# Two pairs of steps turned into one bank and divided together in an attention stage

## The edit

Two pairs are transposed into one bank of 512 columns by four transposes in one take of the ring; `plan` issues this after every second pair. One reciprocal of 32 sums and one product of 256 values then do the division. `CTX` is laid out with the pair of pairs ahead of the half of the tokens, and `b_turn` takes its two halves from there. The number of transposes and the copies to `YC` stay.

```diff
@@ plan
-            if o == "v":
-                out.extend(("back", k) for k in pairs)
-                divided.extend(pairs)
+            if o == "v" and len(pairs) == 2:
+                out.append(("back", pairs[0] // 2))
+                divided.append(pairs[0] // 2)
                 pairs.clear()
@@ tiles
-        CTX = sb("CTX", [P, 2, 2, 256], F32, behind)
+        CTX = sb("CTX", [P, 2, 2, 2, 128], F32, behind)
-        RC = ab("RC", [P, 2, 8], F32)
+        RC = ab("RC", [P, 32], F32)
@@ TensorE
                 elif what == "back":
-                    e.wait_ge(ev, i + 1)
+                    e.wait_ge(ev, 2 * i + 2)
                     e.wait_ge(d_cf, 16)
-                    half_turn(s, YC[:, i % 2, :], identf)
+                    c = take(s)
+                    for m in range(2):
+                        for T in range(2):
+                            at = 256 * T + 128 * m
+                            t = eng.transpose(bank(c, at, at + 128), YC[:, m, 128 * T:128 * T + 128], identf)
+                    t.then_inc(full[c], 1)
                 elif what == "b_turn":
-                    for k in range(4):
-                        read(e, ("back", 4 * (i // 2) + k))
-                    half_turn(s, CTX[:, i // 2 % 2, i % 2, :], identf)
+                    for k in range(2):
+                        read(e, ("back", 2 * (i // 2) + k))
+                    c = take(s)
+                    for k in range(2):
+                        t = eng.transpose(bank(c, 128 * k, 128 * k + 128), CTX[:, i // 2 % 2, k, i % 2, :], identf)
+                    t.then_inc(full[c], 1)
@@ ScalarE, weighed
-                    made(e, ("back", h - 2))
+                    made(e, ("back", h // 2 - 1))
@@ VectorE, divide
-                b, a = k // 4, k % 4
+                b, a = k // 2, k % 2
                 c = use["back", k][0]
-                src = bank(c, 0, 256).rearrange("p (t h x) -> p t h x", t=2, x=16)
+                src = bank(c).rearrange("p (h x) -> p h x", x=16)
                 made(e, ("back", k))
                 read(e, ("back", k - 1))
-                eng.reciprocal(RC[:, :, :], src[:, :, :, 8]).then_inc(sums, 1)
+                eng.reciprocal(RC[:, :], src[:, :, 8]).then_inc(sums, 1)
                 made(e, ("b_turn", 2 * b - 3))
                 e.wait_ge(sums, k + 1)
-                eng.tensor_tensor(CTX[:, b % 2, :, 64 * a:64 * a + 64].rearrange("p t (h d) -> p t h d", d=8), src[:, :, :, 0:8],
-                                  RC[:, :, :].unsqueeze(3).broadcast_to([P, 2, 8, 8]), ALU.mult).then_inc(free[c], 1)
+                eng.tensor_tensor(CTX[:, b % 2, a, :, :].rearrange("p t (h d) -> p (t h) d", d=8), src[:, :, 0:8],
+                                  RC[:, :].unsqueeze(2).broadcast_to([P, 32, 8]), ALU.mult).then_inc(free[c], 1)
```

## The program it belongs to

```python
attn = jax.nn.softmax(scores, axis=-1)
ctx = jnp.einsum('bkgts,bksd->bkgtd', attn, v)
ctx = ctx.reshape(b, N_HEADS, T, hd).transpose(0, 2, 1, 3).reshape(b, T, d)
return ctx @ Wo + b_out
...
x = x + _layernorm(_L0_attn_ref(_layernorm(x, axis=-1), ...), axis=-1)
x = x + _layernorm(_L0_ffn_ref(_layernorm(x, axis=-1), ...), axis=-1)
```

## The kernel as it stood

| What | Value |
|---|---|
| Median of 3 runs | 661.83 us (661.36 to 662.26) |
| The profiled execution: its own time, its span | 665.16 us, 663.4 us |
| Busy over the span: TensorE, VectorE, ScalarE, GpSimd | 633.0, 530.1, 419.4, 321.5 us |
| First and last reciprocal of `divide` | 61.5 us, 250.7 us |
| 150 to 200 us, busy: TensorE, VectorE, ScalarE, GpSimd | 48.91, 46.10, 42.23, 33.47 us |
| 200 to 250 us, busy: TensorE, VectorE, ScalarE, GpSimd | 44.39, 32.30, 39.77, 34.09 us |
| Granted clock of TensorE in all of these stretches | 1.00 |

### One profiled run, no edit

The page is one execution under the profiler, slowest core; times in us unless marked ns, Lnnn a source line. Parts: engine busy times, 40 slices in busy tenths (PEclk is TensorE's granted clock), DMA queues, the critical chain, the costliest instruction groups (busy, mean ns, idle before and its releaser), DMA issues.

```text
span 663.4 us, 15279 instructions
## 1 busy us (share of the span) xinstructions
PE 633.0 (95%) x5914; PEld 514.1 (77%) x5914; DVE 530.1 (80%) x1055; ACT 419.4 (63%) x786; POOL 321.5 (48%) x516
## 2 busy tenths in 40 slices
PE   8987899999999979999989999999999999999995
PEld 6754455655556547888879999999999999888884
DVE  5799999999998733579768888888887888558886
ACT  2446788888887875542257777777877787422222
POOL 3235567767667662100365454545454430078763
PEclk9999999999999999999999999999999999999999
DMA  3864434545640000000375786777776864032211
GB/s 99 168 147 77 84 83 97 110 110 135 124 74 19 13 12 14 17 0 2 119 265 205 246 282 219 260 241 250 239 271 223 265 222 151 25 95 81 88 56 63
DMA packets 79670, 87.09 MB, mean 131 GB/s; under 512 B 54352, under 2 KB 69072, under 8 KB 79600
## 3 DMA queue, kind: packets, MB, share of 16 engines
q0 software_dynamic: 11872, 54.53, 25.0%
q1 hardware_dynamic: 67312, 31.08, 19.5%
q10 hardware_dynamic: 416, 0.52, 0.2%
HBM read 63.83 MB, written 9.31 MB: 110 GB/s over the span
## 4 chain that ended last, share of the span: by engine, by line
PE 79%; DVE 11%; issue 4%; ACT 3%; POOL 2%; another core or an unknown queue 1%; DMA 0%; POOLq 0%; DVEq 0%; ACTq 0%
PE PS L547 75%; DVE NM L1052 3%; DVE NM L1048 2%; PE PS L558 2%; PE PS L754 1%; ACT PF L901 1%; POOL PF L1470 1%; ACT WH L856 1%; DVE X L1317 1%; PE PS L702 1%; DVE RR L1013 0%; POOL RS L1413 0%; DVE HF L1257 0%; DMA QT<-NMT 0%
## 5 line engine op out<-in xcount | busy, mean ns | idle before, releaser
L1257 DVE TENSOR_TENSOR HF<-SS,PS 128x256 f32<-128x256 f32 (+2 forms) x141 | 68.6, 486 | 73.5 <-PE PS L547 34.3
L1336 DVE TENSOR_TENSOR WL<-RAW,WH 128x768 fp32r<-128x768 f32 x125 | 118.3, 957 | 4.4 <-ACT WH L856 3.5
L947 ACT ACTIVATE SS<-PS 128x256 f32<-128x256 f32 (+2 forms) x141 | 61.9, 439 | 83.9 <-PE PS L547 64.2
L1470 POOL TENSOR_SCALAR_AFFINE_SELECT PF<-PF 128x512 f32<-128x512 f32 x128 | 83.1, 673 | 54.3 <-ACT PF L901 54.3
L547 PE MATMUL PS<-WH,HH 128*128 128x256 f32 x355 | 103.5, 292 | 2.6 <-DVE HL L1350 1.5
L856 ACT ACTIVATE HH<-HF 128x256 fp32r<-128x256 f32 (+1 forms) x120 | 58.1, 484 | 72.5 <-DVE HF L1257 61.3
L856 ACT ACTIVATE WH<-RAW 128x768 fp32r<-128x768 f32 x125 | 103.4, 841 | 0.0
L901 ACT ACTIVATE PF<-PS 128x1536 f32<-128x1536 f32 x64 | 92.8, 1450 | 15.3 <-PE PS L547 13.6
L547 PE MATMUL PS<-WL,HH 128*128 128x256 f32 x355 | 100.3, 282 | 0.0
L547 PE MATMUL PS<-WH,HL 128*128 128x256 f32 x355 | 100.3, 282 | 0.0
L547 PE MATMUL PS<-XGL,WH 128*128 128x256 f32 x320 | 90.5, 283 | 0.0
(11 more groups left out here) (206 smaller groups left out, 1464.0 us busy)
## 6 DMA issues: line engine op xcount, KB each, us to landing
ys<-YO SPq DMA_DIRECT2D x16, 256.0 KB
RAW<-in_wsh SPq DMA_DIRECT2D x4, 768.0 KB, 5.0
XT<-in_xt SPq DMA_DIRECT2D x8, 256.0 KB, 3.3
X<-in_x SPq DMA_DIRECT2D x8, 256.0 KB, 3.4
xn<-YY SPq DMA_DIRECT2D x16, 128.0 KB, 1.7
out<-X SPq DMA_DIRECT2D x15, 128.0 KB
ys<-YO SPq DMA_DIRECT2D x7, 128.0 KB
RAW<-in_wsh SPq DMA_DIRECT2D x2, 384.0 KB, 4.9
```

The lines of the kernel that those rows point to most:

```text
L947: eng.activation(ss, both(i, bank(b))[0], ACT.Silu).then_inc(free[b] if dense(i) else silu, 1)
L1257: eng.tensor_tensor(hf, ss, both(c, bank(b))[1], ALU.mult).then_inc(free[b], 1)
L1336: eng.tensor_tensor(WL[q % 2][:, c], RAW[raw_of(q)][:, c], WH[q % 2][:, c].bitcast(F32), ALU.subtract).then_inc(w_lo, 1)
L1470: eng.affine_select(out=o, in_=o, pattern=[[0, 4], [1, 128]], base=0, channel_multiplier=-1, compare_op=ALU.is_ge, fill=0.0).then_inc(zero ...
```

## On the chip

New time over old: 0.9974, so close to no change.

| | Before | After |
|---|---|---|
| Median, 9 runs each | 661.64 us | 659.83 us |
| Ratio, 95% interval | | 0.9974 (0.9966 to 0.9983) |
| Profiled execution, span | 663.4 us | 658.2 us |

The kernel became 1.8 us faster. The two profiled spans differ by 5.2 us, but most of that isn't the change. The profiled execution of before was simply a long one. Inside attention, from the exponential of step 1 to that of step 63, before took 195.29 us and after 193.24 us: 2.05 us less, which fits the timed 1.8 us.

The account below looks back on a forecast made before the run. The prediction took TensorE and VectorE in attention as both nearly full, TensorE carrying most of the chain. A net 0.1 to 0.15 us in 16 groups gave 661.8 - 1.8 = 660.0 us, range 655.5 to 664.5 us.

Parts of the forecast that it names:

- No saving of TensorE work: Attention: TensorE keeps its transposes and loses only 16 takes of a bank from the ring of four, so no TensorE saving.
- 6.2 us of VectorE time saved: Attention division on VectorE: merged pair 0.26 + 0.42 = 0.68 us against 1.07 us, 0.39 us saved in each of 16 groups.
- Only the part that shortens a wait of TensorE reaches the end: Attention: of VectorE's 6.2 us only shortened TensorE waits count; weight loads had waited 3.2 us for the product, in 8 places.
- A net 0.1 to 0.15 us in each of 16 groups: Attention: kept division grows from 0.48 to about 0.68 us, the one two steps earlier goes; net about 2 us in all.
- The risk named, that the ring hands out other banks: Attention: banks just read by row-maxima reductions, with longer division, cost TensorE 0.2 us per group, about 665 us; slower 0.24.

## Looking back

### Why the prediction came out right in time and not in its reasons

The forecast was 660.0 us (655.5 to 664.5), and the kernel took 659.83 us against 661.64 before. The time was met, in good part by luck: of the reasons some fell. A group below is four steps of attention, in which two pairs are transposed and divided.

**The main cause.** The larger part of the gain is TensorE's: in the steady part of attention a group went from 13.10 to 12.78 us, by two things of about 0.14 to 0.18 us each. (1) Four transposes in one run took 0.41 us, and two runs of two took 0.36 + 0.19 us; the changed kernel with the run parted again took 0.9987 of the time of before, against 0.9974 unparted. (2) With 16 takes of a bank fewer, the score block that follows no longer needs the bank that the division is reading. The changed kernel with the bank order of before took 0.9988 of the time of before and 12.97 us for a group; the kernel before, with only two banks exchanged in six groups so that this wait goes, also took 0.9988, and 12.96 us. Taking either back so costs about half of the gain of 0.26%; each ratio is known to about 0.09%, so the shares are rough. In the changed kernel both need the shorter division (see below).

**What VectorE's time gave by itself.** Not all of the gain is TensorE's. Steps 17 to 21 went from 13.14 to 12.80 us and steps 45 to 49 from 11.07 to 10.66 us. There, parting the transposes cost nothing (12.80 and 10.67 us), and the old bank order cost nothing (12.79 and 10.50 us), but the kernel before with only the first reciprocal of each group left out took 12.89 and 10.77 us. So some 0.55 of the 2.05 us gained in attention is VectorE time.

**"No saving of TensorE work."** This is the step that failed. The forecast counted transposes, and their number stays; but their cost depends on what stands behind them. A transpose took about 0.10 us, and a run of them with bf16 matmuls on 32x32 next took 0.17 to 0.18 us more than one with a float32 routing product next (two: 0.36 against 0.19 us; four: 0.59 against 0.41 us). The change takes away one such changeover in a group. Parted into two runs again, with the routing products between, the kernel took 660.65 us, and a group 0.11 us more. The Trainium skill, TensorE: Matmul & The Clock Gate, section Step-by-step: what each phase is for, says that the drain of one matmul overlaps the fill of the next when they stand back to back. Ahead of float32 products the trace agrees, as four transposes took about twice the time of two; ahead of the bf16 matmuls it doesn't, and the measurement decides. Why that changeover costs 0.17 us wasn't tried.

**"6.2 us of VectorE time saved."** Too large: the product was priced rightly at 0.42 us, the reciprocal of 32 took 0.344 and not 0.26 us, and what a group saves is about 0.25 us, 4 us in all. An element of the reciprocal costs some 6 ns, not 1. The Trainium skill, VectorE: DVE Perf Modes, section First, the fixed hardware budget, says that the reciprocal is an iterative divide with a repeat count of 8; the 6 ns, against 1 ns for a product, agree in kind.

**"Only the part that shortens a wait of TensorE reaches the end."** Right, and the place decides. Without the reciprocal at the place where the change drops a division, the kernel measured 0.9993 of before (0.9983 to 1.0003), 0.4 us, and VectorE's wait for TensorE grew from 1.2 to 3.0 us in 80 us. Without the one at the place that keeps its division, it measured 0.9977, 1.2 us. In the first twelve steps (5 to 17) the first of these gave nothing and the second 0.60 us, so VectorE is full there at the kept place only; the change saves at the other place and adds 0.23 us at this one, which fits that it gave nothing there (37.93 against 37.81 us). This last link is argued and not measured apart.

**"A net 0.1 to 0.15 us in each of 16 groups."** The sum was met and the shape wasn't: the first three groups lost 0.12 us together, the next eight gained 0.13 to 0.90 us each, 2.84 us together, and the last fourteen steps lost 0.67 us.

**What the forecast missed on VectorE's side.** Its saving is also the condition for TensorE's. With the division work of before done at the one place that is left, the kernel took 664.80 us, 1.0044 of before, and a group took 13.06 us, with VectorE's row maxima at the head of the chain of waits: nearly all of TensorE's gain was gone. The rest of that loss lies in the first and the last steps, and part of it is a lower clock.

**The risk named, that the ring hands out other banks.** It came true with the other sign for most of attention. It took away a wait in six groups, and from step 46 on put one in: the last fourteen steps took 40.56 instead of 39.89 us, of which 0.33 us is the bank order by the run with the old one. A further 0.3 to 0.5 us of the gain is one wait near step 32: TensorE waited 0.5 us there for the transfer of the row maxima, behind other transfers in SyncE's queue, where the issue of a transposing transfer had taken 3.60 us; after, it took 2.69 us, and a gap of 0.09 us was left. Why it is shorter wasn't tried. TensorE's saving put at nothing and VectorE's at too much of the net thus cancelled in the sum, and that is the luck.

### What to carry to other kernels

Where work passes through a ring of buffers, dropping one user changes the buffer of every later one; write out the table of who follows whom in which buffer, before and after, and look for a long reader ahead of an early taker. Price an instruction on TensorE by the start of the next one of another kind, and for each kind that can follow, not by its count: here the same two transposes took 0.19 us ahead of float32 products and 0.36 us ahead of bf16 matmuls on 32x32. When two engines are both nearly full, ask of each saving at which place in the period it falls: 0.27 us less in each group was worth 0.4 us over the kernel at one place, within the noise, and 1.2 us at the other.

### What the hardware showed that was not expected

In five of the eight profiled executions TensorE's granted clock fell for some microseconds early in attention. The stretches of the kernel with two banks exchanged (us, then TensorE, weight loads, VectorE, ScalarE, GpSimd busy, granted clock, DMA share, GB/s):

```profile
54.00:56.00 2.00, 1.58 (x35) 0.86 (x36) 1.89 (x5) 0.95 (x2) 1.48 (x2) 1.00 0.00 0
56.00:58.00 2.00, 0.96 (x16) 0.56 (x13) 2.00 (x4) 1.56 (x3) 0.00 (x0) 0.51 0.04 8
58.00:60.00 2.00, 2.00 (x14) 0.97 (x7) 1.93 (x7) 1.02 (x3) 1.35 (x2) 0.50 0.00 0
60.00:62.00 2.00, 2.00 (x11) 0.62 (x13) 1.75 (x4) 0.40 (x1) 0.52 (x3) 0.50 0.00 0
62.00:64.00 2.00, 2.00 (x30) 1.05 (x22) 0.57 (x4) 0.59 (x2) 0.39 (x2) 0.79 0.88 158
```

The clock went to 0.50, the 1.2 GHz level, for about 6 us, after stretches in which TensorE was busy for 2.59 of 4 and 1.58 of 2 us, and the step that it hit (4 to 5) took 7.29 us instead of 5.94. The changed kernel has the same busy times in these stretches (2.59 of 4 us from 50 to 54 us, 1.58 of 2 us behind them) and kept 1.00 in its profile, and so did the kernel before, with 2.17 of 4 us. With such a fall in them, steps 1 to 5 took 15.97 us (two banks exchanged), 15.65 us (run parted), 15.05 us (second reciprocal left out) and 14.70 us (two reciprocals at one place) against 14.31 us: it costs 0.4 to 1.7 us where it hits, up to as much as the whole change gave. It comes in some executions and not in others, so the experiments are compared by medians of many executions and by stretches of steps without a fall.
